# Second layer norm moved to VectorE, and a new order of weight chunks, refills and row loads ahead of the experts

### What is the reference?

```python
h = layernorm(x) * (1 + ca) + sa                  # first norm, modulated per batch
x = x + ga * attention(h)                         # linear attention, 32 heads of 8, group norm
h = layernorm(x) * (1 + cb) + sb                  # second norm, modulated per batch
logits = h @ gate_w.T                             # 8 experts, the two best of each token
for e in range(8):
    out += weight[:, e] * ((silu(h @ w1[e].T) * (h @ w3[e].T)) @ w2[e].T)
x = x + gb * out
```

### Which lines change?

- ScalarE's normalising of the second norm goes. VectorE does `(x - mean) * scale row` and then `(h * inverse root) + shift row`, each as four instructions of 128x256, in place of two instructions of 128x1024. Its wait for the old scatters moves to VectorE.
- The statistics of the last batch use the other buffer half (index 1). GpSimd puts one scatter of batch 5 ahead of the last roots.
- ScalarE makes the high chunks 1 to 7 of expert 0 together; VectorE makes the low chunks 2 to 7 in another order, two of them (3 and 4) behind the last routing. TensorE waits for each chunk of expert 0 as it needs it.
- The loads of expert 1's chunks are split around the first row load as 1, 4 and 3 chunks in place of 2, 4 and 2; the loads count on one semaphore for each half. The second block of rows is loaded ahead of the next expert's padding.
- The fillers on TensorE (`keep_busy`) have other numbers and places.

```diff
@@ SyncE
-            refill(0, 2)
+            refill(0, 1)
...
-            refill(2, NCH - 2)
+            refill(1, 5)
...
-            refill(NCH - 2, NCH)
+            refill(5, NCH)
...
-                if more:
-                    pad(sp, e + 1)
                 full = again + 1
...
+                else:
+                    with sp.If(again > 0):
+                        load_rows(BLK, 1)
+                    pad(sp, 1)
@@ TensorE
-                    keep_busy(10)
+                    keep_busy(8)
                     ranks()
-                    keep_busy(2)
+                    keep_busy(6)
...
-                    keep_busy(18)
-                if prv and not cur:
-                    keep_busy(10)
+                    keep_busy(22)
...
+                if cur and not nxt:
+                    keep_busy(3)
                 if prv and not cur:
-                    keep_busy(4)
+                    keep_busy(3)
...
+                        if first and not e:
+                            pe.wait_ge(wp_l, chunk_of(2 * KH * F - F + f * P) + 1)
@@ ScalarE
-                if prv:
-                    if nxt:
-                        wait(act, scat, 16 + (i - 2) * 128)
-                        second_norm(i - 1, q)
...
-                    second_norm(B - 2, q)
-                    high_chunks((1, 2))
-                if last and i == B:
-                    second_norm(B - 1, q)
+                    high_chunks(range(1, NCH))
...
-                    if n == 0:
-                        hold(act, raw_ld, (e + 2) * (16 * NCH))
+                    if n % NCHH == 0:
+                        hold(act, raw_ld[n // NCHH], (e + 2) * (16 * NCHH))
@@ VectorE
             def scale_rows(b, q):
-                dve.wait_ge(xn2_r, b + 1)
+                w = 1 if isinstance(b, int) and b == B - 1 else 0
+                dve.wait_ge(root, b + 4)
+                dve.wait_ge(bn2, b + 1)
                 h = routed_rows(b, 1 - q)[:, :, 0:D]
-                dve.tensor_tensor(h, h, modb[1 - q][:, 1:2, :].broadcast_to([P, NJ, D]), ALU.mult).then_inc(md_l, 1)
+                for j in range(NJ):
+                    ins = dve.scalar_tensor_tensor(h[:, j, :], xb(b, j * D, D), nm[:, 0, w, j:j + 1], modb[1 - q][:, 1, :],
+                                                   ALU.add, ALU.mult)
+                ins.then_inc(md_l, 1)
                 return h
...
-                dve.tensor_tensor(h, h, modb[1 - q][:, 2:3, :].broadcast_to([P, NJ, D]), ALU.add).then_inc(h2_r, 1)
+                for j in range(NJ):
+                    ins = dve.scalar_tensor_tensor(h[:, j, :], h[:, j, :], rs[:, w, j:j + 1], modb[1 - q][:, 2, :],
+                                                   ALU.mult, ALU.add)
+                ins.then_inc(h2_r, 1)
...
-                for n in range(2, 5):
-                    low_chunk(n)
                 keep_logits(B - 1)
                 two_best(B - 1)
                 routing(B - 1)
-                low_chunk(5)
+                low_chunk(2)
                 routed(B - 1, 1)
...
             dve.tensor_copy(tab[:, 2 * E:3 * E], base[:, :]).then_inc(pad_r, 1)
+            for n in range(3, 5):
+                low_chunk(n)
@@ GpSimd
                     scatter(i - 3, 1 - q, SPLIT)
+                    scatter(i - 2, q, 0, 1)
                     roots(i, None, i + 4)
-                    scatter(i - 2, q)
+                    scatter(i - 2, q, 1)
```

More of the change, by code:

```diff
@@ L36 @@
 WC = 3 * KH * F // NCH
-UPC = -(-2 * KH * F // WC)
+NCHH = NCH // 2
 EPS = 1e-5
@@ L237, in adaln_moe_kernel @@
         x_ld = [sem(f"x_ld{n}") for n in range(4)]
-        raw_ld = sem("raw_ld")
+        raw_ld = [sem(f"raw_ld{n}") for n in range(2)]
         mc_exp, mc_sil, mc_ps, mc_v, mc_st, mb_ld = (sem(n) for n in ("mc_exp", "mc_sil", "mc_ps", "mc_v", "mc_st", "mb_ld"))
@@ L249, in adaln_moe_kernel @@
         gao_z, gao_ld, o_ps, x1_r, x1_st = (sem(n) for n in ("gao_z", "gao_ld", "o_ps", "x1_r", "x1_st"))
-        ln2_l, bn2, xn2_r, md_l, h2_r = (sem(n) for n in ("ln2_l", "bn2", "xn2_r", "md_l", "h2_r"))
+        ln2_l, bn2, md_l, h2_r = (sem(n) for n in ("ln2_l", "bn2", "md_l", "h2_r"))
         t2_ps, h2T_r, l_ps, ro_l, dc_r, ex_r, mk_r, r_ps, rp_l, sl_r, scat = (
@@ L314, in load_chunk @@
             eng.dma_start(raw[:, n * WC:(n + 1) * WC],
-                          we[bass.ds(e, 1), :, n * WC:(n + 1) * WC].rearrange("o p n -> (o p) n")).then_inc(raw_ld, 16)
+                          we[bass.ds(e, 1), :, n * WC:(n + 1) * WC].rearrange("o p n -> (o p) n")).then_inc(raw_ld[n // NCHH], 16)
         def slots(b, q):
@@ L412, in expert @@
                 hold(sp, pad_st, e * 16 + 16)
-                if more:
-                    pad(sp, e + 1)
                 full = again + 1
-                with sp.If(again > 0):
-                    with sp.Fori(1, full) as k:
-                        load_rows(e * CAP + k * BLK, g0 + k)
+                if e:
+                    pad(sp, e + 1) if more else None
+                    with sp.If(again > 0):
+                        with sp.Fori(1, full) as k:
+                            load_rows(e * CAP + k * BLK, g0 + k)
+                else:
+                    with sp.If(again > 0):
+                        load_rows(BLK, 1)
+                    pad(sp, 1)
+                    with sp.If(again > 1):
+                        with sp.Fori(2, full) as k:
+                            load_rows(k * BLK, k)
                 with sp.If(tail > 0):
@@ L580, in step, with chunk_of @@
                         mm.then_inc(t2_ps, 1)
+                if cur and not nxt:
+                    keep_busy(3)
                 if prv and not cur:
-                    keep_busy(4)
+                    keep_busy(3)
                     ranks()
             steps(pe, step, -1, B + 1, 2, B - 3)
+            def chunk_of(at):
+                return (at + P - 1) // WC
             def turn(g):
@@ L599, in expert @@
                 hi, lo = whi[half], wlo[half]
-                hold(pe, wp_l, (e + 1) * NCH if e else UPC)
+                if e:
+                    hold(pe, wp_l, (e + 1) * NCH)
                 def up(g, f):
@@ L701, in _ @@
             act.activation(sT1[:, :, :], cT, ACT.Exp, scale=-1.0).then_inc(mc_exp, 1)
[L703 to L713, removed]
             def first_norm(b):
                 wait(act, t1_ps, b * 2)
-                norm(b, lambda j: xn[:, j, :], 1, b + 1).then_inc(xn_r, 1)
+                act.wait_ge(root, b + 1)
+                for j in range(NJ):
+                    ins = act.activation(xn[:, j, :], xb(b, j * D, D), ACT.Identity, bias=nm[:, 1, 1, j:j + 1],
+                                         scale=rs[:, 1, j:j + 1])
+                ins.then_inc(xn_r, 1)
             def high_weights(dst, chunk):
@@ L724, in high_chunks @@
             def high_chunks(chunks):
-                act.wait_ge(raw_ld, 16 * NCH)
                 for n in chunks:
+                    if n % NCHH == 0:
+                        act.wait_ge(raw_ld[n // NCHH], 16 * NCHH)
                     high_weights(0, n)
@@ L787, in step @@
                     exponents(i - 2)
-                    high_chunks((3, 4, 5, 6, 7))
             steps(act, step, -1, B + 1, 2, B - 3)
@@ L1078, in step @@
                 if prv:
+                    wait(dve, scat, 16 + (i - 2) * 128)
                     h = scale_rows(i - 1, q)
@@ L1098, in last_steps @@
                 residual(B - 1)
-                layer_stats(B - 1, 0, ln2_l, B + 2, bn2)
+                layer_stats(B - 1, 1, ln2_l, B + 2, bn2)
                 shift_rows(B - 2, 1, scale_rows(B - 2, 1))
@@ L1146, in _ @@
             dve.tensor_copy(tab[:, 0:2], tabf[:, 0, 0:2]).then_inc(tab_r, 1)
-            for n in range(6, NCH):
+            for n in range(5, NCH):
                 low_chunk(n)
@@ L1231, in roots @@
                 w0, w1 = (0 if b2 is not None else 1), (2 if b1 is not None else 1)
-                if b2 is not None:
+                if isinstance(b2, int) and b2 == B - 1:
+                    w0, w1 = 1, 2
+                    hold(pool, bn2, B)
+                    hold(pool, xn_r, B)
+                elif b2 is not None:
                     hold(pool, bn2, b2 + 1)
-                    hold(pool, xn2_r, b2)
+                    hold(pool, h2_r, b2)
                 if b1 is not None:
```

### Where does the old version spend its time?

The page is one execution under the profiler, slowest core; times in us unless marked ns, Lnnn a source line. Parts: engine busy times, 40 slices in busy tenths (PEclk is TensorE's granted clock), DMA queues, the critical chain, the costliest instruction groups (busy, mean ns, idle before and its releaser), DMA issues.

```text
span 815.2 us, 13340 instructions
## 1 busy us (share of the span) xinstructions
PE 782.2 (96%) x4483; PEld 667.1 (82%) x4483; DVE 456.6 (56%) x1093; ACT 323.5 (40%) x529; POOL 310.8 (38%) x318
## 2 busy tenths in 40 slices
PE   5999999998889999999999999999999999999995
PEld 3778878877678889898988889898989889897985
DVE  4767889877764446535553743474365446434351
ACT  3454454533362344424442632353263334423240
POOL 2222566557744253243325043404325052243323
PEclk9999999998999999999999999999999999999998
DMA  9501322223867246153713443354237132232212
GB/s 362 192 20 46 101 99 99 99 99 126 267 157 187 51 72 180 35 107 74 193 35 72 129 109 74 73 162 99 48 80 203 37 50 45 36 60 54 48 33 24
DMA packets 44682, 82.25 MB, mean 101 GB/s; under 512 B 5778, under 2 KB 28634, under 8 KB 44354
## 3 DMA queue, kind: packets, MB, share of 16 engines
q0 software_dynamic: 16576, 26.30, 17.0%
q1 hardware_dynamic: 21124, 36.20, 13.6%
q10 hardware_dynamic: 6912, 18.88, 7.8%
HBM read 55.65 MB, written 26.10 MB: 100 GB/s over the span
## 4 chain that ended last, share of the span: by engine, by line
PE 80%; DVE 7%; POOL 4%; issue 4%; DMA 1%; ACT 1%; DVEq 0%; SPq 0%; ACTq 0%; POOLq 0%
PE ps L611 41%; PE ps L623 22%; PE ps L506 4%; POOL xg L1258 3%; PE ps L595 2%; PE ps L647 2%; PE ps L559 2%; PE ps L496 1%; DVE st L882 1%; PE ps L478 1%; PE ps L551 1%; DMA rows<-xg 1%; PE ps L466 1%; PE ps L662 1%; DVE X L1050 1%
## 5 line engine op out<-in xcount | busy, mean ns | idle before, releaser
L1318 POOL DMA_INDIRECT out<-ysb,rowid x67 | 106.9, 1596 | 312.7 <-DVE ysb L1182 276.1
L611 PE MATMUL ps<-xhi,whi 128*128 128x512 f32 x512 | 161.0, 395 | 0.9 <-DVE hf L1165 0.9
L611 PE MATMUL ps<-xlo,whi 128*128 128x512 f32 x512 | 160.9, 395 | 0.2 <-DVE xlo L1134 0.2
L611 PE MATMUL ps<-xhi,wlo 128*128 128x512 f32 x512 | 161.0, 395 | 0.0
L828 ACT ACTIVATE sg<-ps 128x512 f32<-128x512 f32 x128 | 76.6, 598 | 208.3 <-PE ps L611 208.3
L1165 DVE TENSOR_TENSOR hf<-ps,sg 128x512 f32<-128x512 f32 x128 | 88.5, 691 | 116.6 <-ACT sg L828 116.6
L623 PE MATMUL ps<-whi,hhi 128*128 128x256 f32 x512 | 144.7, 283 | 0.0
L623 PE MATMUL ps<-wlo,hhi 128*128 128x256 f32 x512 | 143.5, 280 | 0.0
L623 PE MATMUL ps<-whi,hlo 128*128 128x256 f32 x512 | 143.5, 280 | 0.0
L1154 DVE TENSOR_TENSOR hlo<-hf,hhi 128x512 fp32r<-128x512 f32 x128 | 88.6, 692 | 69.9 <-ACT hhi L807 69.9
L611 PEld LDWEIGHTS ps<-xlo,whi 128*128 128x128 f32 x512 | 96.0, 188 | 24.1 <-DVE xlo L1134 0.6
(11 more groups left out here) (183 smaller groups left out, 935.3 us busy)
## 6 DMA issues: line engine op xcount, KB each, us to landing
raw<-we ACTq DMA_DIRECT2D x48, 384.0 KB, 4.2
rows<-xg SPq DMA_DIRECT2D x20, 512.0 KB, 3.9
raw<-we SPq DMA_DIRECT2D x16, 384.0 KB, 5.6
xg<-padt SPq DMA_DIRECT2D x8, 532.0 KB, 7.5
out<-X SPq DMA_DIRECT2D x8, 512.0 KB
modb<-modscr SPq DMA_DIRECT2D x8, 384.0 KB, 4.1
X<-x SPq DMA_DIRECT2D x1, 2560.0 KB, 17.4
X<-x SPq DMA_DIRECT2D x3, 512.0 KB, 10.8
```

The costliest lines, as they stand in the source:

```text
L611: mm = pe.matmul(ps[f % 2 * 2 + n_][:, :], a[:, at:at + P], b_[:, k, :], start=(k == 0 and a is hi and b_ is xhi), stop=(k == KH - 1 and b ...
L1318: pool.indirect_dma_start(out, bass.IndirectOffsetOnAxis(ap=rowid[:, t:t + 1], axis=0), ysb[:, t, :], None, bounds_check=B * S - 1, oob_is ...
```

### How long did it take before?

| what | value |
|---|---|
| time, median of 3 runs (lowest to highest) | 817.01 us (815.37 to 817.12) |
| profiled execution, its time / its span | 816.89 us / 815.2 us |
| busy over the span: TensorE, VectorE, ScalarE, GpSimd | 96%, 56%, 40%, 38% |
| VectorE busy, 82 to 165 us (the steps of the loop) | 71.46 of 83.00 us |
| granted TensorE clock, 165 to 205 us / 241 to 815 us | 0.87 / 0.99 |
| TensorE busy, 241 to 815 us (experts) | 562.75 of 574.00 us |
| TensorE's wait for the second block's rows (line 595), us, once | 1.6 |
| load of a block of rows (512 KB), median from issue to landing | 3.9 us |
| four statistics of 128x256 in a row on VectorE (line 882) | 1.41 us |
| gating of 128x256 from PSUM on VectorE (line 1182), mean of one | 482 ns |

### What did the forecast say?

The experts fill 574 of 815 us, TensorE busy for 562.75, which the change does not shorten; gains lie before them and in the passage. 817.0 + 0.7 - 2.5 - 0.95 - 1.6 = 812.6 us, between 808.5 and 816.0.

### Faster or slower?

Run time stayed within half a per cent, down by 0.28%.

The changed kernel takes 814.89 us (median of 12 executions, 813.79 to 816.35) against 816.92 us for the kernel before, measured beside it. The ratio is 0.9972, with a 95% interval of 0.9958 to 0.9985: 2.0 us less by the medians. The span of the profiled execution fell from 815.2 to 812.9 us.

What follows compares the result with a forecast made beforehand.

Steps and rivals of the forecast that it cites:

- ScalarE's pass was hardly on the path in the loop: Loop steps: dropping ScalarE's normalising pass, over at 102.46 us against VectorE's 102.36, gains only 0.1 us a step.
- 0.4 us more on VectorE a step, 0.7 us in all: Loop: eight 256-column instructions replace two of 1024 on VectorE; over six steps 0 to 2 us lost, 0.7 likeliest.
- the experts start 2.5 us earlier: Passage from loop to experts: over 5 us comes earlier on VectorE, but expert 0 starts only 2.5 us earlier.
- the end of VectorE's wait for ScalarE (2.95 us): Last batch, before the experts: VectorE's 2.95 us wait for ScalarE goes, part of over 5 us earlier there.
- the low chunks that move away: Last batch: of 2.69 us of low chunks on VectorE, most come later, ahead of the last routing.
- the first rows' load: Start of expert 0: the first rows still wait for batch 5's scatters, which gain about one GpSimd scatter and idle time.
- the two waits within the first block: Expert 0: TensorE's waits go, 0.95 us for weights in the first block and 1.6 us for the second block's rows.
- The way to slower: Loop on VectorE: at 482 ns per new instruction a pass takes 1.93 us, 8.5 us lost, 820.5 us; chance of slower 0.10.

### Why the prediction held, and which of its steps failed

The forecast was 812.6 us, and the changed kernel takes 814.89 us. The direction and the range held, but two terms of the sum were wrong in opposite ways, and one cause was not in it.

That the time fell into the range is in part luck: the loss on VectorE was several times what the sum allows for it, and a gain from the fillers, which the sum leaves out, covered most of the difference.

**Main cause of the outcome.** The second norm on VectorE makes the kernel slower: moved alone, it took 821.27 us against 817.04 us. The gain of 2.0 us is what other parts of the change bring beyond that, two of which were tried by themselves. Loading the second block's rows ahead of the padding, with half the weight loads to wait for, alone gave 814.56 us (2.5 us less); the fillers of TensorE, moved alone, gave 815.78 us against 817.79 us for the kernel before beside it (2.0 us less). With the old fillers alone put back into the changed kernel the whole gain is gone (817.86 us), and with the norm of batches 0 to 5 put back on ScalarE it more than triples (810.50 us, 6.5 us below the kernel before; its granted clock, 0.994 to 0.995 as a mean over the span, was also above the 0.986 to 0.991 of the kernel before, and what that is worth was not separated). As ratios, the three parts tried alone sum to +0.46% - 0.41% - 0.22% = -0.17%, where the whole change measures -0.28%; the two agree within the intervals, which are each about 0.15% wide on either side. The parts need not add up, however: the fillers are worth 2.0 us alone and 3.0 us within the change. What the norm of the last two batches, the new order of low chunks, of the refills and of the one scatter are worth by themselves was not tried and stays open.

**Right: ScalarE's pass was hardly on the path in the loop.** It ended at 102.46 us, when VectorE was busy until 102.36 us anyway, so dropping it brought next to nothing there. With it put back, the loop was faster, not slower: the context statistics of batch 7 came 3.1 us earlier than in the changed kernel.

**Wrong: 0.4 us more on VectorE a step, 0.7 us in all.** This is the term that was mis-sized most. A pass of four 256-column instructions takes 1.66 us by itself, where one of 1024 columns took 1.22: 0.44 us more a pass, 0.88 us a step. The forecast took the width's price from the statistics (1.41 us for four), and then let most of it vanish off the path. It does not vanish: from one step of the loop to the next the lag behind the kernel before grows by 0.3 to 1.0 us, and the moment at which batch 6 is transposed comes 4.5 us later. With the norm of batches 0 to 5 back on ScalarE the time falls by 4.4 us, 3.6 us of it at equal clock, in place of the 0.7 us of the forecast. If the rest of the time goes by columns, four instructions instead of one cost 3 times a fixed part, an estimate of 0.44 / 3 = 0.15 us each; that the new instruction is also of another kind (`scalar_tensor_tensor` for `tensor_tensor`) was not tried apart. The Trainium skill, in VectorE: DVE Perf Modes, section "The TRN2 errata — SBUF-src ops pay a fixed extra latency per instruction", gives (N + 151) / 0.96 ns for a float32 `tensor_tensor` of N columns. The trace agrees: that is an estimate of 1.22 us for 1024 columns, as measured, and 1.70 us for four of 256, where `scalar_tensor_tensor` took 1.66 us.

Beside GpSimd's multiplication of `owg` (1.27 us) the first pass takes up to 2.74 us, 1.08 more than alone; the old pass took 1.89 us there, 0.67 more. The Trainium skill, in SBUF — State Buffer, section "Who interferes with whom", says that a VectorE instruction with two inputs in SBUF contends with a GpSimd instruction that reads SBUF. The trace agrees in that the pass grows only where it overlaps that multiplication (2.17 to 2.74 us for the four batches with overlap, 1.66 or 1.67 us for the four without); no run here moved the multiplication away.

**Wrong: the experts start 2.5 us earlier.** They start at 214.79 us against 214.69 us. The forecast credited the end of VectorE's wait for ScalarE (2.95 us) and the low chunks that move away, and these do come off. But the loss in the loop takes them back: the second norm of batch 6 is transposed 4.5 us later, and the first rows' load, which the forecast named as the limit, is issued at 206.1 us in both kernels. Between the transposes of batch 6 and those of batch 7 stood a thing that the sum didn't contain: ten fillers in TensorE's queue, 4.3 to 4.6 us of matmuls whose results nobody reads, ahead of transposes whose data was ready. In the kernel before, those data were ready at 197.66 us and the transposes began at 200.53 us. With the later rows and the old fillers, in the run of the norm alone, they begin at 205.42 us. The new fillers let them begin at 200.04 us. The change in the fillers was in the diff, and the forecast passed over it.

A part of that hold is the clock. In the kernel before, TensorE ran from 194 to 200 us at a granted clock of 0.50; ten fillers took 4.61 us there and 2.54 us a little later at 1.00, and the 16 logits matmuls ahead of them 2.94 us against 1.93. At the high level the two together would be over in about 4.5 us, an estimate from these rows, and so by about 197.8 us, just when the data was ready. The changed kernel has 1.00 over the same stretch. So moving the fillers removed work from ahead of the transposes and went together with a higher clock there; which of the two is worth more stays open.

**Right, in mechanism and size: the two waits within the first block.** The forecast had 0.95 us for the weights and 1.6 us for the second block's rows. Both waits are gone from the trace, and these edits alone gave 2.5 us. What the forecast didn't see is the next in line: the gate weights land at 248.84 us and hold VectorE, TensorE waits 0.46 us behind them, and 0.8 us go back at the second block in the changed kernel.

**The way to slower.** The forecast gave 8.5 us lost, and so 820.5 us, if each new instruction took 482 ns, as a gating read from PSUM does. One new instruction by itself does show 468 to 486 ns, but the records of four in a row overlap: they start 0.4 us apart and fill 1.66 us, not 1.93. Moved alone, the norm cost 4.2 us, half of the 8.5. That this run ended at 821.27 us, near 820.5, is chance, as the 820.5 still holds the gains elsewhere. The mechanism, a loss on VectorE's path in every step, was the real one, and only the other parts of the change covered it.

### What carries over to other kernels?

Splitting one long VectorE instruction into four for the sake of per-row scalars cost about 0.15 us for each further instruction here; on an engine that is busy for 86% of a loop, as here, count it as lost time, step by step, even where it relieves another engine. Read a change that bundles several edits as several terms, and look for each one at what the engine's queue holds ahead of the work that is ready: fillers stand in that queue as real work does, and at the low clock level they took up to 1.8 times as long here. When a wait is removed, name the next one that ends there (here the gate weights behind the rows) before its full length is credited.

### What was not expected of the hardware?

The granted TensorE clock fell in a stretch in which TensorE's records are unbroken. Windows of the changed kernel (columns as above):
```profile
185.00:200.00 15.00, 12.21 (x78) 9.76 (x76) 13.54 (x51) 6.48 (x10) 10.74 (x14) 1.00 0.38 132
200.00:205.00 5.00, 4.74 (x34) 3.93 (x34) 4.72 (x38) 1.45 (x3) 3.56 (x4) 0.58 0.27 95
205.00:210.00 5.00, 5.00 (x17) 4.10 (x16) 3.41 (x29) 1.03 (x2) 2.89 (x3) 0.50 0.59 168
```
Between 205 and 210 us the clock stands at 0.50, that is 1.2 of 2.4 GHz, with TensorE busy for all 5.00 us. In the 7 us before it fell, shortly after 200 us, TensorE had idled for 2.08 us ahead of the transposes at 195.88 us and had then run short groups with gaps. The run with the loop's norm back on ScalarE had idled for 2.01 us at the same place, and its clock fell less (0.72 from 200 to 206 us, against 0.57), so the idle time alone doesn't decide it; the cause stays open. The 16 logits matmuls of 8 columns took 3.56 us there, against 1.93 us in the run with the loop's norm back on ScalarE. This differs from execution to execution of the same kernel: of the 12 of the changed kernel, five have a mean clock of 0.994 over the span and take 813.79 to 814.74 us, and four have 0.983 to 0.986 and take 815.35 to 816.35 us, 1.8 us more by the medians (815.9 against 814.07 us). All six with the loop's norm back have 0.994 or 0.995. So about 0.8 us of the 4.4 us between these two kernels goes with the clock: against the five executions at 0.994 the difference is 3.6 us (814.07 - 810.50). The gain over the kernel before does not hang on it: the four executions of the changed kernel at 0.986 to 0.990, where the kernel before ran (0.986 to 0.991), took 814.54 to 815.35 us.
